# Layer-1 cross attention: order of the shift split on VectorE and of the shift turns on TensorE

**Profile.** How to read it: one execution, slowest core, us unless ns; L and a number is a source line. 1 busy time by engine, 2 the same in 40 slices (tenths; PEclk the granted TensorE clock), 3 DMA queues, 4 the chain that set the end, 5 groups by cost and what they waited for, 6 DMA issues and landing times. The chain is left out here.

```text
span 1978.5 us, 32373 instructions
## 1 busy us (share of the span) xinstructions
PE 1729.8 (87%) x10528; PEld 1346.9 (68%) x10530; DVE 1120.1 (57%) x2630; ACT 1113.8 (56%) x2300; POOL 285.8 (14%) x203
## 2 busy tenths in 40 slices
PE   7689999999999999999989997478989899885554
PEld 6478888888888888888848554267767677543322
DVE  3456665556666655566414213656777766437966
ACT  5367777777777777777603210035656565517622
POOL 2000000000000000000000000114445454501900
PEclk9799999999999999999999988689999999985567
DMA  7000000000000000000250221122222222630000
GB/s 268 3 6 7 3 5 5 5 3 5 5 5 3 5 5 5 3 5 4 88 204 20 107 96 49 32 71 60 68 61 71 55 64 61 224 113 1 1 1 11
DMA packets 53762, 89.41 MB, mean 45 GB/s; under 512 B 9489, under 2 KB 19225, under 8 KB 52514
## 3 DMA queue, kind: packets, MB, share of 16 engines
q1 hardware_dynamic: 53666, 88.17, 14.3%
HBM read 60.88 MB, written 0.52 MB: 31 GB/s over the span
## 5 line engine op out<-in xcount | busy, mean ns | idle before, releaser
L488 PE MATMUL cross_pc_ps<-layer_ctx_hl,cross_pt_hi 128*128 128x512 f32 x1024 | 371.4, 402 | 1.9 <-DVE cross_pt_lo L640 1.8
L640 DVE TENSOR_TENSOR cross_pt_lo<-cross_t_ps,cross_pt_hi 128x512 fp32r<-128x512 f32 x256 | 165.6, 687 | 333.3 <-ACT cross_pt_hi L583 333.3
L490 PE MATMUL cross_pc_ps<-layer_ctx_hl,cross_pt_lo 128*128 128x256 f32 x1024 | 287.0, 280 | 0.0
L1772 DVE TENSOR_REDUCE cross_chunk_max<-cross_ps 128x1 f32<-128x512 f32 (+1 forms) x256 | 172.8, 687 | 97.2 <-PE cross_ps L1521 95.2
L488 PEld LDWEIGHTS cross_pc_ps<-layer_ctx_hl,cross_pt_hi 128*128 128x128 f32 x1024 | 192.4, 188 | 47.8 <-ACT cross_pt_hi L583 2.5
L490 PEld LDWEIGHTS cross_pc_ps<-layer_ctx_hl,cross_pt_lo 128*128 128x128 f32 x1024 | 193.3, 189 | 3.7
L1647 ACT ACTIVATE layer1cross_probs<-cross_ps 128x512 f32<-128x512 f32 x256 | 145.9, 596 | 70.5 <-PE cross_ps L1551 63.5
L571 ACT ACTIVATE cross_probs<-cross_probs,cross_negmax 128x512 f32<-128x512 f32 x256 | 183.6, 731 | 2.3 <-DVE cross_negmax L662 2.3
L651 DVE CUSTOM_DVE_ANT_0 cross_probs<-cross_s_ps,cross_rrms 128x512 f32<-128x512 f32 x256 | 166.0, 684 | 18.0 <-PE cross_s_ps L468 9.5
L550 ACT ACTIVATE cross_sq_hi<-cross_k_ps 128x512 fp32r<-128x512 f32 x128 | 76.7, 599 | 171.6 <-PE cross_k_ps L447 171.6
L1458 POOL TENSOR_TENSOR cross_halves<-layer1cross_probs 128x512 f32<-128x512 f32 x120 | 152.7, 1299 | 13.9 <-ACT layer1cross_probs L1647 13.9
(11 more groups left out here) (362 smaller groups left out, 3659.1 us busy)
## 6 DMA issues: line engine op xcount, KB each, us to landing
cross_stacks<-cross_k_hi SPq DMA_DIRECT2D x256, 64.0 KB, 2.0
cross_stacks<-cross_k_lo SPq DMA_DIRECT2D x128, 64.0 KB, 2.0
queries_wq<-in_wq SPq DMA_DIRECT2D x4, 1024.0 KB, 8.8
queries_raw<-in_ctxT SPq DMA_DIRECT2D x4, 1024.0 KB, 7.9
queries_raw<-in_ctx SPq DMA_DIRECT2D x4, 1024.0 KB, 5.4
layer_rows_w<-in_wo SPq DMA_DIRECT2D x4, 1024.0 KB, 8.0
layer_wide_w<-in_wq_s SPq DMA_DIRECT2D x4, 1024.0 KB, 13.1
layer_rows_w<-in_wo_s SPq DMA_DIRECT2D x1, 4096.0 KB
```

The source lines that it names most:

```text
L488: nc.tensor.matmul(pc_ps[:, q, :], pt_hi[:, q, cols], ctx_hl[:, tile, :], start=(tile == 0), stop=False)
L490: last = nc.tensor.matmul(pc_ps[:, q, 0:CD], pt_lo[:, q, cols], ctx_hl[:, tile, 0:CD], start=False, stop=(tile == NT - 1))
L640: nc.vector.tensor_tensor(pt_lo[:, q, :], t_ps[:, q, :], pt_hi[:, q, :].bitcast(F32), ALU.subtract).then_inc(ptlo_done, 1)
L1772: nc.vector.tensor_reduce(chunk_max[:, k, p % SPAN:p % SPAN + 1], ps[:, ring_bank("max", p, k), 0:width(p)], AX_X, ALU.max)\
```

**Timings so far.**

| | before |
|---|---|
| median of 3 runs | 1979.38 us (1978.18 to 1980.81) |
| the profiled execution's own time | 1980.2 us |
| its span | 1978.5 us |
| mean granted TensorE clock | 0.918 |
| TensorE matmul busy | 1729.8 us (87%) |
| VectorE busy | 1120.1 us (57%) |
| ScalarE busy | 1113.8 us (56%) |
| GpSimd busy | 285.8 us (14%) |

**Computes.**

```python
def _ln(t, w, b):
    m = jnp.mean(t, axis=-1, keepdims=True)
    v = jnp.var(t, axis=-1, keepdims=True)
    return (t - m) * jax.lax.rsqrt(v + EPS) * w + b
def _attn(q, k, v):
    s = jnp.einsum('bhqd,bhkd->bhqk', q, k) * SCALE
    p = jax.nn.softmax(s, axis=-1)
    return jnp.einsum('bhqk,bhkd->bhqd', p, v)
...
q = _ln((x @ Wq + bq).reshape(b, s1, H, HD), qn_w, qn_b)      # H = 16, HD = 32, s1 = 256
kv = jnp.concatenate([y_main @ Wk + bk, y_main @ Wv + bv], axis=-1)
kv = kv.reshape(b, s2, H, 2 * HD)                              # s2 = 4080
k = _ln(kv[..., :HD], kn_w, kn_b)
v = kv[..., HD:]
ctx = _attn(qT, k.transpose(0, 2, 1, 3), v.transpose(0, 2, 1, 3))
```

**Change tried.** On VectorE, in a step that closes a span, the shifts are split before the variance of the new keys is reduced instead of after it; normalised keys and the copy of the shifts keep their places. On TensorE, the turns of the shifts and the turn of the change come between the value products of chunk m and the sums of chunk m - 1 instead of behind the sums.

```diff
@@ TensorE @@
                 if 0 <= m < N:
                     values(m)
-                if 0 <= m - 1 < N:
-                    sums(m - 1)
                 if order.closes(p):
                     turn_shifts(p // SPAN, 0)
                     turn_shifts(p // SPAN, 1)
                 if order.closes(p - 1) and (p - 1) // SPAN % PER > 0:
                     turn_change((p - 1) // SPAN)
+                if 0 <= m - 1 < N:
+                    sums(m - 1)
@@ VectorE @@
-                if n < N:
-                    variances(n)
                 if order.closes(p):
                     split_shifts(p // SPAN)
                 if n < N:
+                    variances(n)
                     keys_normed(n)
                 if order.closes(p):
                     copy_shifts(p // SPAN)
```

**Outcome.** The edit cost 0.55% of the run time.

| | before | after |
|---|---|---|
| median | 1979.38 us (1978.18 to 1981.84, 5 runs) | 1990.71 us (1988.59 to 1992.24, 5 runs) |
| ratio to before | | 1.0055 (95% interval 1.004 to 1.007) |
| span of the profiled execution | 1978.5 us | 1989.0 us |
| mean granted TensorE clock | 0.918 | 0.917 |

What follows compares the result with a forecast made beforehand. TensorE was taken to bound the stretch, waiting at 16 closing steps for VectorE's chain. Terms 8.8 + 2 - 3.1 = +7.7 us on 1979.4 gave 1987 us, range 1971 to 1992.

Steps and rivals of the forecast that it cites:

- The main mechanism: At the 16 span-closing steps, the end of VectorE's chain (variance, split, normalised keys, copy) sets when the next chunk starts.
- moving the split about 1 us forward: Closing steps: split starts at 1504.49, but GpSimd's additions until 1507.50 hold it, so it still ends near 1507.9.
- Eight closings: Closing steps with the split held: variance (0.69) and rstd wait (0.62) follow it uncovered; 0.9 to 1.3 us each, +8.8.
- the other eight: Closing steps where nothing holds the split: four lose 0.5 us of uncovered wait, four with TensorE late nothing; +2 us.
- The first step that was mis-sized: TensorE's sums moved behind the turned change cover the wait for ScalarE's factor, 3.1 us in all, taken off the time.
- The second step that was wrong: TensorE's sums moved behind the turned shifts, in closing steps, fill its idle time and shorten nothing.
- The other way that the forecast named: Early split slips ahead of GpSimd's additions, keys normalised 1.2 us sooner in 8 steps: 1969 us; faster by over 0.2%: 0.27.

**Why the prediction was right in sign and near in size, and which of its terms were not.**

**The time.** The forecast was 1987 us, 7.7 us more than before; the median was 1990.71 us, 11.3 us more (ratio 1.0055, interval 1.004 to 1.007). Inside the stretch that the change touches, the traces differ by 8.2 us. The main mechanism, a longer chain on VectorE, was forecast rightly. That the sum came out so near is in part luck: one term was put too high, another covers gains and losses that cancel, and an effect of TensorE's clock that it left out happened to be averted by the other half of the change.

**The cause of the loss, shown.** VectorE's new order makes it. With that order alone the kernel took 2005.24 us, with TensorE's new order alone 1977.83 us, beside 1981.48 us for the kernel before. So VectorE's order costs 23.8 us alone and some 13 us where TensorE's new order stands beside it (1977.83 to 1990.71, and up to 15 if each is taken against the kernel before that ran beside it, 1981.48 and 1979.38 us), and TensorE's order costs nothing in either place. VectorE's chain from a span's last maximum to the copy of the turned shifts got longer, and the next chunk's score product starts behind that copy. In the closing that the traces were compared on, the chain from the last maximum to the next product is 6.08 us instead of 5.05. The variance (0.67) used to stand ahead of the split, and ScalarE made the rstd, the reciprocal standard deviation of the keys, while VectorE split the shifts; now variance and the wait for the rstd (0.62) come one after the other behind the split, 1.3 us. The split's earlier start gives back only 0.3 us of it. Over the 16 closings the chains grew by 9.3 us, and TensorE's time without work in the stretch by 9.2 us (37.9 to 47.1) while its busy time stayed (351.1 and 349.9).

**Why the early start gives so little.** The forecast was that moving the split about 1 us forward would not end it sooner, as GpSimd's two additions hold it until they are through. That is what happened: the cast took 1.21 us and the subtraction, at most 0.171 us before, 1.18 us, and they ended with the first and the second addition. With GpSimd's additions put behind the split, both took 0.17 us in all 16 closings and the kernel after fell to 1970.29 us. The Trainium skill's page "SBUF — State Buffer", section "Who interferes with whom", says that VectorE's casts in a two-port mode contend with GpSimd, that its two-input operations with both inputs in SBUF contend with a GpSimd instruction that reads SBUF, and that whichever comes first keeps the shared ports for its whole instruction, while a reduction never contends on this chip. By that rule the traces agree: the held operations end with GpSimd's instructions, while the variance's reduction, in the kernel before, took its usual 0.69 us with the additions running beside it.

**Terms of the sum.** Eight closings were to lose 0.9 to 1.3 us each, 8.8 us; seven lost 1.04 to 1.08, 7.4 together, and the eighth, the last, has no new keys behind it and lost nothing. Of the other eight, four were to lose 0.5 us each and four nothing, 2 us. They came to 1.9 us, but by cancelling: four, the first closing of the stretch among them, lost 0.68 to 0.75 us each and two more 0.1 and 0.3, while two got 0.4 and 0.8 us shorter. Together 9.3 us against 10.8. Two slips of the forecast bear on nothing here: eight closings at 1.2 us are 9.6 us and not 9.4, and the range's lower end of 1971 us left out the 1969 us of its own other way.

**The first step that was mis-sized.** Covering TensorE's wait for ScalarE's factor was put at -3.1 us, eleven waits of 0.28 us in full. The wait did vanish, but all the rest of the change in the stretch comes to 8.2 - 9.3 = -1.1 us, and not all of that is the wait. Eight stretches from a copy to the next closing's last maximum hold this wait and had the full clock in both traces: they got 0.6 us shorter together, where eight waits make 2.2. The other seven differ by -1.8 to +1.3 us, -0.5 together; the last, 1.8 us shorter, had a granted clock of 0.91 before and 1.00 after. The timelines of one step that closes no span say why the wait gives little. Before:

```profile
1517.77 1.93 PE L1568 MATMUL cross_ps<-layer1cross_probs,cross_v 128*32 128x256 f32 x32
...
1520.69 0.48 PE L1521 MATMUL cross_ps<-cross_stacks,cross_queries 96*128 96x512 f32 x1
...
1521.46 0.50 PE L1521 MATMUL cross_ps<-cross_stacks,cross_queries 96*128 96x512 f32 x1 [0.28 <-ACTq L1685]
```

After:

```profile
1527.66 1.93 PE L1568 MATMUL cross_ps<-layer1cross_probs,cross_v 128*32 128x256 f32 x32
...
1530.90 0.73 PE L1521 MATMUL cross_ps<-cross_stacks,cross_queries 96*128 96x512 f32 x2
...
1531.43 1.29 DVE L1772 TENSOR_REDUCE cross_chunk_max<-cross_ps 128x1 f32<-128x512 f32 x2 [0.92 <-PE cross_ps L1521]
```

The wait of 0.28 us stood between two score products. Without it the second comes sooner, but the first comes 3.24 us behind the value products instead of 2.92, so the covered wait went mostly into a later first product.

**The second step that was wrong.** It was said that TensorE's sums moved behind the turned shifts "fill TensorE's idle time and shorten nothing". Under the new VectorE order they are worth 12 to 15 us: 2005.24 us with the sums ahead of the turns, 1990.71 us with the sums behind them. What the forecast left out is TensorE's clock. In one closing with the sums first, TensorE stood 2.02 us without a break ahead of the next products and the granted clock dropped to 0.65 in the 3 us behind; in the like closing with the sums in the gap it stayed at 1.00. Over the whole stretch the clock was 0.93 and 0.98, the busy times for the same matmuls 362.7 and 349.9 us, 12.8 us apart, and the time without work 47.3 and 47.1 us. This saving did not enter the measured difference as a gain, since the kernel before had 0.97 there: it averted a loss that VectorE's part alone would have brought.

**The other way that the forecast named** (1969 us) was an early split that slips in ahead of GpSimd. It did not slip in: the subtraction was held in seven closings, and in the eighth the split was held just as before. Where GpSimd was made to wait for it, the kernel did end below the kernel before (1970.29 us, ratio 0.9945), but the kernel before with the same wait was better still (1963.44 us, 0.9905).

**What to carry to other kernels.**

Before an operation is moved forward on an in-order engine, list what it covered where it stood: here the split covered the round trip to ScalarE for the rstd, and moved ahead of the variance it laid that trip open (0.62 us). Then look at what another engine runs in the new place: small VectorE operations that took 0.17 us took as long as GpSimd's additions beside them, and holding GpSimd back, for 1.3 us in seven closings and up to 5.1 us in others, was worth 18 us on the kernel before, where reordering VectorE alone cost 23.8. When an idle gap can't be removed, work put into it can still pay through TensorE's clock: here 12 to 15 us under the new VectorE order, and 3.7 us under the old one.

**What the hardware showed that was not expected.**

A stop of 2.02 us on TensorE, with 0.65 us of idle shortly before it and only 1.03 us of small turns between, was followed by a granted clock of 0.65 and then 0.78 over the next two 3 us windows; two stops of 1.47 and 1.01 us with 1.93 us of work around the turns were not. The length of the last stop does not decide alone. In the same kernel another stop of 2.02 us, with TensorE busy without such a stop ahead of its turns, was followed by 1.00 and 1.00, while in the kernel after, at the first closing, two stops of 1.68 us with 1.03 us of turns between were followed by 0.55 and 0.88. These cases are read from traces; no run varied the stop alone.

The VectorE order alone, which adds about 1 us to a chain, cost 23.8 us. Of the 21 us by which its stretch is longer than before, 9.4 are time without work on TensorE (47.3 against 37.9) and 11.6 are more busy time for the same matmuls (362.7 against 351.1), at a granted clock of 0.93 against 0.97. And one wait more on GpSimd, at which it stood up to 4.7 us, took 20.4 us off the kernel after.
